# A one-core transformer block: the static orders of all engines replaced, and bn_stats taken over pairs of tiles

**Trace summary.** The page is one execution under the profiler, slowest core; times in us unless marked ns, Lnnn a source line. Parts: engine busy times, 40 slices in busy tenths (PEclk is TensorE's granted clock), DMA queues, the critical chain, the costliest instruction groups (busy, mean ns, idle before and its releaser), DMA issues.

```text
span 95.7 us, 1717 instructions
## 1 busy us (share of the span) xinstructions
PE 86.6 (91%) x463; PEld 51.7 (54%) x463; DVE 78.4 (82%) x325; ACT 80.2 (84%) x247; POOL 54.9 (57%) x71
## 2 busy tenths in 40 slices
PE   5999978999979989898999989999999999999900
PEld 1575635534526444253495466449569449869900
DVE  5389868969999999999995899999893996673480
ACT  5139899899799999999999998989899994594840
POOL 6829574196930325965799440754874489670450
PEclk9999999999999999999999999999999999999999
DMA  2858894635441303140000003030003012023115
GB/s 55 244 144 233 213 302 128 170 112 117 105 114 39 71 0 82 27 94 19 0 7 3 0 0 110 0 110 0 0 3 116 0 43 70 0 87 109 30 51 169
DMA packets 11716, 7.60 MB, mean 79 GB/s; under 512 B 806, under 2 KB 10810, under 8 KB 11706
## 3 DMA queue, kind: packets, MB, share of 16 engines
q1 hardware_dynamic: 11706, 7.49, 28.7%
HBM read 3.55 MB, written 2.10 MB: 59 GB/s over the span
## 4 chain that ended last, share of the span: by engine, by line
PE 47%; ACT 38%; DVE 3%; DMA 3%; issue 3%; SPq 1%; POOLq 1%; POOL 1%; DVEq 0%
ACT psum L510 27%; PE psum L713 15%; PE psum L763 12%; PE psum L727 5%; PE psum L660 4%; DMA x_s<-x 3%; PE psum L687 3%; PE psum L749 3%; ACT hid L486 2%; ACT h1T L480 2%; ACT cols_n L454 2%; PE psum L757 2%; ACT qk L454 2%; ACT fc L523 1%; ACT rows_n L347 1%
## 5 line engine op out<-in xcount | busy, mean ns | idle before, releaser
L444 POOL TENSOR_TENSOR rstd<-mv,half_neg 128x4 f32<-128x4 f32 (+1 forms) x36 | 34.3, 960 | 32.9 <-DVE mv L608 14.8
L510 ACT ACTIVATE psum<-psum 128x1024 f32<-128x1024 f32 (+7 forms) x48 | 36.6, 763 | 0.7 <-PE psum L732 0.5
L727 PE MATMUL psum<-rot 128*128 128x512 bf16 (+3 forms) x80 | 20.3, 348 | 2.7 <-ACT psum L510 1.0
L713 PE MATMUL psum<-cols_n,wqk 128*128 128x512 f32 (+1 forms) x36 | 16.6, 570 | 0.5 <-ACT cols_n L454 0.5
L713 PE MATMUL psum<-cols_n,w_c 128*128 128x512 f32 (+1 forms) x36 | 16.0, 558 | 0.0
L763 PEld LDWEIGHTS psum<-w_c,hid 128*128 128x128 f32 x128 | 15.6, 192 | 0.8 <-issue 0.3
L763 PE MATMUL psum<-w_c,hid 128*128 128x128 f32 x128 | 15.7, 275 | 0.0
L727 PEld LDWEIGHTS psum<-rot 128*128 128x128 bf16 x80 | 6.6, 97 | 14.2 <-ACT psum L510 5.7
L553 ACT ACTIVATE rows_n<-psum 128x128 f32<-128x128 f32 x32 | 8.4, 275 | 4.4 <-PE psum L763 4.3
L638 DVE SCALAR_TENSOR_TENSOR x_s<-psum,rstd,x 128x128 f32<-128x128 f32 x32 | 8.9, 340 | 3.1 <-POOL rstd L444 3.1
L585 DVE BATCH_NORM_STATS2 stats<-x_s 128x6 f32<-128x128 f32 x32 | 6.9, 279 | 3.4 <-DMA x_s<-x 3.4
(11 more groups left out here) (90 smaller groups left out, 135.1 us busy)
## 6 DMA issues: line engine op xcount, KB each, us to landing
x_s<-x SPq DMA_DIRECT2D x7, 256.0 KB, 3.8
rot<-qk SPq DMA_DIRECT2D x14, 128.0 KB, 2.3
out<-x_s SPq DMA_DIRECT2D x7, 256.0 KB, 2.3
table<-tables SPq DMA_DIRECT2D x3, 256.0 KB, 5.7
x_s<-x SPq DMA_DIRECT2D x2, 128.0 KB, 2.8
table<-tables SPq DMA_DIRECT2D x2, 128.0 KB, 3.0
w_f<-w SPq DMA_DIRECT2D x2, 128.0 KB, 4.6
out<-x_s SPq DMA_DIRECT2D x2, 128.0 KB, 2.0
```

What stands on the lines that cost most here:

```text
L444: ready[k].done(eng.tensor_tensor(rstd[:, g, slot[k], t], mv[:, g, slot[k], t, 1], half_neg[:, 0:tiles], ALU.pow), n)
L510: exps.done(eng.activation(bank[:, 0:width], bank[:, 0:width], ACT.Exp, scale=scale_qk, accum_out=sums[:, g, s, j:j + 1]), n, j, s)
L713: made[name].done(eng.matmul(banks.of(name, n)[:, 0:tiles * P], weight, cols_n[:, g, c], start=True, stop=True), n)
L727: mm = eng.matmul(bank[:, at:at + width], query, qk_r[:, g0 + c, 1, 0:width], start=True, stop=c < gb)
```

**Timings so far.**

| | before |
|---|---|
| time, median of 3 (lowest to highest) | 97.01 us (96.97 to 97.25) |
| the profiled execution's own time | 97.54 us |
| span of its profile | 95.7 us |
| TensorE matmul, busy | 86.6 us (91%), 463 instructions |
| TensorE weight load, busy | 51.7 us (54%) |
| VectorE, busy | 78.4 us (82%), 325 instructions |
| ScalarE, busy | 80.2 us (84%), 247 instructions |
| GpSimd, busy | 54.9 us (57%), 71 instructions |
| mean granted TensorE clock | 0.998 of full speed |

**Computes.**

```python
def _layernorm(x, axis=-1, eps=1e-05):
    m = jnp.mean(x, axis=axis, keepdims=True)
    v = jnp.var(x, axis=axis, keepdims=True)
    return (x - m) / jnp.sqrt(v + eps)

def attn(h, Wq, Wk, fc1_w, fc1_b, fc2_w, fc2_b):       # h is 2 x 2048 x 128, one head
    q = (h @ Wq.T).astype(jnp.bfloat16)
    k = (h @ Wk.T).astype(jnp.bfloat16)
    q, k = _apply_rope(q, pos, 32.0), _apply_rope(k, pos, 32.0)
    scores = jnp.einsum('bqhd,bkhd->bhqk', q, k) / HDIM ** 0.5
    exp_qk = jnp.where(causal, jnp.exp(scores), 0.0)
    o = jnp.swapaxes(exp_qk.sum(axis=-1), 1, 2)         # only the row sums are used
    o = jax.nn.relu(o @ fc1_w.T + fc1_b)                # 1 -> 16
    return o @ fc2_w.T + fc2_b                          # 16 -> 128

def ffn(x, W1, b1, W2, b2):                             # the gate always picks expert 1
    return jax.nn.relu(x @ W1[1] + b1[1]) @ W2[1] + b2[1]   # 128 -> 256 -> 128

x = x + _layernorm(attn(_layernorm(x), ...))
x = x + _layernorm(ffn(_layernorm(x), ...))
```

**Modification.** The list of steps is replaced by another: other orders, other banks, some steps on another engine. `bn_stats` reads two tiles at once, interleaved element by element, so that its even-element results are one tile's and its odd-element results the other's; one `tensor_scalar` over the unit's tiles (times 1/128, plus EPS) stands in for the `bn_aggr` of each tile. Scratch rows of `spare` are made separate. `QUARTERS` is False, so `fc2` keeps its banks. Steps counted by engine, from the two lists:

| steps | before | after |
|---|---|---|
| blank matmuls | 13 | 8 |
| `part3` with `stat3` on ScalarE / VectorE | 3 / 6 | 2 / 7 |
| `part5` with `stat5` on ScalarE / VectorE | 7 / 2 | 3 / 6 |
| `norm1` on ScalarE / VectorE / GpSimd | 3 / 0 / 4 | 1 / 2 / 4 |
| `norm4` on ScalarE / VectorE / GpSimd | 0 / 4 / 5 | 2 / 0 / 7 |
| `cos` on VectorE / GpSimd | 7 / 0 | 6 / 1 |
| `rope` on VectorE / GpSimd | 4 / 3 | 6 / 1 |
| copies of `tr1` and `trz` on ScalarE / VectorE | 13 / 5 | 11 / 7 |

```diff
--- before.py
+++ after.py
@@ -34,50 +34,53 @@
 
...
 STEPS = """
-mask.0 repeat.0 load_x.0 load_wqk.0 load_x.2 swapneg.0 load_x.1 stat1.0 blank.4 tr1.0@6 load_x.5 var1.0 +tr1.0.A
-blank.1 wqk.0@5 rstd1.0 +wqk.0.A load_b1.0 stat1.2 load_b2.0 blank.2 spread.0@4 load_table.0.0 k.0@6 +spread.0.A
-load_fc.0 tr1.1@5 stat1.1 load_table.3 q.0@3 var1.2 +tr1.1.A var1.1 +k.0.D rstd1.2 blank.1 k.1@4 b2mean.0 stat1.5
-load_x.4 q.1@5 b2.0 rstd1.1 +q.0.D fc.0@6 norm1.2.A rotk.0 load_table.0.1 rotq.0 blank.1 spread.1@2 load_table.1
...
-stat5.3.A fc2.7@5 hT.8@1 h0.6@0 stat4.5 +trz.4.A h1.6@4 rstd5.3 part3.7.A stat3.7.A +h0.6.D h0.4@3 +hT.8 rstd3.7
-var4.5 +h1.6.A out.3 fc2.8@0 rstd4.5 h1.4@2 part3.8.A stat3.8.A +h0.4.D store.3 y.6@7 norm4.5.P +h1.4.A x1.7 stat4.7
-rstd3.8 var4.7 rstd4.7 trz.5@6 x1.8 part5.6.A stat5.6.A y.4@5 +trz.5.D norm4.7.P stat4.8 rstd5.6 var4.8 h0.5@6 rstd4.8
-part5.4.A stat5.4.A out.6 trz.7@4 norm4.8.P h1.5@3 +trz.7.A +h0.5.D store.6 rstd5.4 trz.8@7 h1.7@4 +h1.5.A h0.7@6
-+trz.8.A out.4 +h1.7.A y.5@2 +h0.7.A store.4 h0.8@7 part5.5.A stat5.5.A h1.8@6 +h0.8.D y.7@5 +h1.8.D rstd5.5 y.8@7
-part5.7.A stat5.7.A out.5 rstd5.7 part5.8.A stat5.8.A out.7 store.5 rstd5.8 store.7 out.8 store.8
+mask.0 repeat.0 load_x.0 load_x.5 load_wqk.0 load_x.1 swapneg.0 load_x.2 stat1.0 blank.4 tr1.0@6 load_fc.0 var1.0
++tr1.0.A rstd1.0 load_table.0.0 stat1.5 blank.3 wqk.0@5 load_w2.0 var1.5 tr1.1@6 stat1.1 load_x.4 spread.0@4 rstd1.5
++wqk.0.A var1.1 load_x.3 +spread.0.A blank.1 q.0@0 stat1.2 +tr1.1.A load_table.0.1 k.0@3 rstd1.1 norm1.5.A q.1@6
+var1.2 load_b2.0 +k.0.D rstd1.2 fc.0@4 load_x.6 +q.0.D rotk.0 spread.1@2 load_x.7 fcmean.0 tr1.5@1 norm1.2.D
++spread.1.A load_table.1 k.1@5 +tr1.5.A rotq.0 ropek.0@3 load_table.2 tr1.2@2 w2mean.0 stat1.4 k.5@1 +tr1.2.A +k.1.D
...
+rstd4.3 exp.8.2.0 stat4.5 norm4.3.P exp.8.3.0 scores.7.0.1@4 var4.5 part5.4.D trz.6@1 rstd4.5 exp.7.0.1 scores.8.2.1@6
++trz.6.D trz.3@0 stat5.2.A exp.8.2.1 norm4.5.P stat5.4.D scores.7.1.0@4 +trz.3.D h1.6@1 exp.7.1.0 rstd5.2 sum.8
+trz.5@7 hT.8@6 h0.6@0 +trz.5.A rstd5.4 sum.7 out.2 +hT.8 hT.7@5 +h1.6.A h0.5@7 +h0.6.D +hT.7 fc2.8@3 out.4 fc2.7@5
+part3.8.A h1.5@1 stat3.8.A +h0.5.D part3.7.A store.4 y.6@2 rstd3.8 store.2 stat3.7.A +h1.5.A x1.8 rstd3.7 stat4.8
+var4.8 h1.3@7 x1.7 part5.6.A rstd4.8 h0.3@4 +h1.3.D stat5.6.A norm4.8.A y.5@6 stat4.7 var4.7 +h0.3.D rstd4.7 rstd5.6
+norm4.7.A trz.8@5 y.3@4 part5.5.A out.6 stat5.5.A +trz.8.A rstd5.5 store.6 trz.7@1 h0.8@7 part5.3.D +trz.7.A h1.8@5
++h0.8.A stat5.3.D h1.7@0 out.5 rstd5.3 +h1.8.A h0.7@3 +h1.7.A y.8@7 +h0.7.A store.5 out.3 y.7@0 part5.8.D store.3
+stat5.8.D rstd5.8 part5.7.D stat5.7.D rstd5.7 out.8 store.8 out.7 store.7
 """
 MATMUL_OF = {3: "fc2", 5: "y"}
 LETTER = {"A": "act", "D": "dve", "P": "pool"}
@@ -167,6 +170,10 @@
         for who, n in self.before[name, unit]:
             for signal in self.emptied(who):
                 signal.wait(engine, *n)
+
+
+def fc2_banks(n):
+    return BACKS[n][2] if QUARTERS else min(2, BACKS[n][2])
 
 
 def first_block(gb, s):
@@ -216,7 +223,7 @@
         b2_h = sb("b2_h", [P, 2, P], BF16)
         b2_s = sb("b2_s", [P, P], BF16)
         means = sb("means", [P, 4], F32)
-        spare = sb("spare", [P, HC, P], F32)
+        spare = sb("spare", [P, 2 + HC, P], F32)
         spread = sb("spread", [P, max(1, len(RAW)), GROUP], F32)
 
         x_s = sb("x_s", [P, n_groups, TILES, P], F32)
@@ -271,7 +278,7 @@
         def width_of(name, unit):
             if name == "scores":
                 return SEGMENTS[BACKS[unit[0]][0] % per_batch][unit[2]]
-            return min(2, BACKS[unit[0]][2]) if name == "fc2" else 1
+            return fc2_banks(unit[0]) if name == "fc2" else 1
 
         banks = Banks(psum, order, width_of, emptied)
         front_of = {(g, j): n for n, (g, j0, tiles) in enumerate(FRONTS) for j in range(j0, j0 + tiles)}
@@ -492,8 +499,35 @@
 
             if k == 5:
                 return banks.tiles("y", n)[:, j, :]
-            half = -(-BACKS[n][2] // 2)
+            half = BACKS[n][2] // fc2_banks(n)
             return banks.wide(j // half + 1, "fc2", n)[:, j // half * GROUP + j % half * P:][:, 0:P]
+
+        def results(k, n, j, count):
+
+            if k == 5:
+                return banks.tiles("y", n)[:, j:j + count, :]
+            half = BACKS[n][2] // fc2_banks(n)
+            if half == 2:
+                return banks.wide(j // half + 1, "fc2", n)[:, j // half * GROUP:][:, 0:count * P].rearrange(
+                    "p (j d) -> p j d", d=P)
+            return banks.wide(j + count, "fc2", n).rearrange("p (j d) -> p j d", d=GROUP)[:, j:j + count, 0:P]
+
+        def statistics(eng, g, k, j0, tiles, source):
+
+            if tiles == 1:
+                return eng.bn_stats(stats[:, g, slot[k], j0, 0:6], source(0, 1)[:, 0, :])
+            for j in range(0, tiles, 2):
+                ins = eng.bn_stats(stats[:, g, slot[k], j0 + j, 0:6], source(j, 2).rearrange("p j d -> p d j"))
+            return ins
+
+        def variance(eng, g, k, j0, tiles):
+
+            WAITS.until(eng, s_eps, 3)
+            if tiles == 1:
+                return eng.bn_aggr(mv[:, g, slot[k], j0, :], stats[:, g, slot[k], j0, :])
+            squares = stats[:, g, slot[k], j0:j0 + tiles, :].rearrange("p (i j) s -> p i (j s)", j=2)[:, :, 2:6:3]
+            dst = mv[:, g, slot[k], j0:j0 + tiles, 1].rearrange("p (i j) -> p i j", j=2)
+            return eng.tensor_scalar(dst, squares, 1.0 / P, EPS, ALU.mult, ALU.add)
 
         @block.scalar
         def _(eng):
@@ -525,7 +559,7 @@
                 elif name == "w2mean":
                     eng.wait_ge(l_w2, 16)
                     for h in range(HC):
-                        ins = eng.activation(spare[:, h, :], w2_f[:, h, :], ACT.Copy, scale=-1.0 / P,
+                        ins = eng.activation(spare[:, 2 + h, :], w2_f[:, h, :], ACT.Copy, scale=-1.0 / P,
                                              accum_out=means[:, h:h + 1])
                     mean_w2.done(ins, 0)
                 elif name == "w2":
@@ -535,7 +569,7 @@
                     w2_done.done(ins, 0)
                 elif name == "b2mean":
                     eng.wait_ge(l_b2, 16)
-                    mean_b2.done(eng.activation(spare[:, 0, :], b2_f[:, :], ACT.Copy, scale=-1.0 / P,
+                    mean_b2.done(eng.activation(spare[:, 1, :], b2_f[:, :], ACT.Copy, scale=-1.0 / P,
                                                 accum_out=means[:, 3:4]), 0)
                 elif name == "b2":
                     mean_b2.wait(eng, 0)
@@ -581,32 +615,23 @@
                         eng.wait_ge(l_x[n], 16)
                     else:
                         x1_done.wait(eng, n)
-                    for j in range(j0, j0 + tiles):
-                        ins = eng.bn_stats(stats[:, g, slot[k], j, 0:6], (x_s if k == 1 else x1)[:, g, j, :])
-                    parts[k].done(ins, n)
+                    src = x_s if k == 1 else x1
+                    parts[k].done(statistics(eng, g, k, j0, tiles, lambda j, count: src[:, g, j0 + j:j0 + j + count, :]), n)
                 elif name in ("var1", "var4"):
                     k = int(name[3])
                     g, j0, tiles, t, _ = unit_of(name, n)
                     parts[k].wait(eng, n)
-                    WAITS.until(eng, s_eps, 3)
-                    for j in range(j0, j0 + tiles):
-                        ins = eng.bn_aggr(mv[:, g, slot[k], j, :], stats[:, g, slot[k], j, :])
-                    var[k].done(ins, n)
+                    var[k].done(variance(eng, g, k, j0, tiles), n)
                 elif name in ("part3", "part5") and who == "dve":
                     k = int(name[4])
                     g, j0, tiles, t, _ = unit_of(name, n)
                     made[MATMUL_OF[k]].wait(eng, n)
-                    for j in range(tiles):
-                        ins = eng.bn_stats(stats[:, g, slot[k], j0 + j, 0:6], result(k, n, j))
-                    parts[k].done(ins, n)
+                    parts[k].done(statistics(eng, g, k, j0, tiles, lambda j, count: results(k, n, j, count)), n)
                 elif name in ("stat3", "stat5") and who == "dve":
                     k = int(name[4])
                     g, j0, tiles, t, _ = unit_of(name, n)
                     parts[k].wait(eng, n)
-                    WAITS.until(eng, s_eps, 3)
-                    for j in range(j0, j0 + tiles):
-                        ins = eng.bn_aggr(mv[:, g, slot[k], j, :], stats[:, g, slot[k], j, :])
-                    var[k].done(ins, n)
+                    var[k].done(variance(eng, g, k, j0, tiles), n)
                 elif name == "sin":
                     wait_table(eng, n)
                     eng.wait_ge(l_swap[n], 32)
@@ -742,7 +767,7 @@
                     banks.free(eng, name, n)
                     taken["hT"].wait(eng, n)
 
-                    half = -(-tiles // 2)
+                    half = tiles // fc2_banks(n)
                     for i in range(tiles // half):
```

(40 more changed lines are left out.)

**After the run.** New time over old: 0.9559, so faster.

| | before | after | after, again in more rounds |
|---|---|---|---|
| time, median (lowest to highest) | 97.0 us (96.97 to 97.25) | 92.72 us (92.2 to 93.45) | 92.97 us (92.58 to 93.3) |
| ratio to before, timed beside it, with its 95% interval | | 0.9559 (0.9477 to 0.964) | 0.9527 (0.9488 to 0.9566) |
| span of the profile | 95.7 us | 90.5 us | 91.2 us |
| busy: TensorE / VectorE / ScalarE / GpSimd | 86.6 / 78.4 / 80.2 / 54.9 us | 82.5 / 77.8 / 73.0 / 55.8 us | 83.3 / 77.8 / 73.2 / 55.8 us |

The kernel is faster by 4.3 us. The prediction was 1.9 us, and its range began at 93.9 us.

The account below looks back on a forecast made before the run. The prediction took TensorE to bound the kernel and summed 0.5 (stalls) + 1.1 (blank matmuls) + 0.3 (end) = 1.9 us off 97.0. It forecast 95.1 us, 93.9 to 96.4 in 8 cases of 10.

Parts of the forecast that it names:

- Little of VectorE's time is on the path: From 40 to 50 us and 70 to 80 us: VectorE busy 9.66 and 7.90 of 10.00 us, TensorE bounding the kernel.
- Only 0.5 us of TensorE's stalls come back: From 10 to 60 us, where all engines were full: TensorE stands about 3 us, of which 0.5 are regained.
- VectorE loses 20 us, and 4 come back: Statistics: bn_stats 26.8 to 20 us, bn_aggr 15.5 to 1.7; five part3 and part5 units moved from ScalarE return about 4.
- Five fewer blank matmuls are worth 1.1 us: Blank matmuls: 13, 5.5 us, become 8, so 2.1 us go; part becomes waiting at the start, leaving 1.1.
- The end is 0.3 us shorter: Behind the last y: 0.94 us of squares and addition become about 0.5, saving 0.4, less some 0.1 for out.8.
- ScalarE loses 5 to 7 us: ScalarE's work falls by 5 to 7 us, mattering only where all engines were full.
- The rival for slower: bn_stats walks interleaved tiles far slower, or reordered loads cost TensorE 3 us before first scores: 97.8 us; slower given 0.07.

**Why the gain was larger than forecast.**

The main cause: the cheaper statistics and the new list pay together and hardly alone. The statistics by pairs in the old list gave a ratio of 0.9991, the new list with a bn_stats and a bn_aggr for each tile 0.9913, both together 0.9527 to 0.9559. So 3 us or more of the 4.3 appear only when both are there: VectorE gets cheap statistics, and the list gives the freed time to other work, most of it ScalarE's. VectorE's busy time therefore hardly fell, 78.4 to 77.8 us, and ScalarE's fell from 80.2 to 73.0 us. At the old price of the statistics the new list keeps VectorE busy 84.8 us, and VectorE is then 63% of the chain of work that ended last, beside 3% in the kernel before and 11% in the changed one.

Point by point:

- **Little of VectorE's time is on the path.** Right for the old list, where 6.5 us less of VectorE's time left the kernel at 97.2 us. But it was carried over to the new list, and this is the step that failed: a share of the old order says nothing of an order that moves work onto the engine. With a bn_stats and a bn_aggr for each tile the new list keeps VectorE busy 10.00 of 10.00 us from 30 to 40 us, its chain runs through VectorE from 28.3 to 72.5 us but for 1.0 us, and the kernel takes 96.05 us.
- **Only 0.5 us of TensorE's stalls come back.** This was the mis-sized term, and it follows from the failed step. The gaps between its matmuls (the time from one start to the next, less the usual interval of that shape) fell from 12.0 to 9.0 us, 3.0 us in all: 0.2 at the start, 1.8 between 10 and 60 us, 1.0 behind 60 us. By its measure, busy time, TensorE stands 3.1 us from 10 to 60 us (46.86 us busy), by its starts 7.4. The forecast also looked for stalls up to 60 us alone, since TensorE reads as busy 10.00 of 10.00 from 70 to 80 us; yet from 70 to 75 us its starts leave 0.5 us of gaps, which the overlapping durations of its matmuls hide.
- **VectorE loses 20 us, and 4 come back.** Wrong in both numbers. The sum (26.8 to 20 us for bn_stats, 15.5 to 1.7 us for the rest) multiplied the mean duration (279 and 161 ns) by the count, but such instructions overlap: 32 bn_stats were busy 6.9 us, 216 ns each, and 64 bn_aggr 6.3 us, 98 ns each. For 96 tiles that is 20.9 and 9.5 us, not 26.8 and 15.5. The pair was sized rightly, 415 ns forecast and 421 measured, but counts 385 ns back to back (two in 0.77 us); the tensor_scalar takes 190 ns, and no run shows the 70 that it was put at. In the old list VectorE's busy time fell by 6.5 us; what came back with the new list is 5.9 us (71.9 to 77.8), of which the five units' statistics are 3.2. The Trainium skill, "VectorE: DVE Perf Modes", section on the TRN2 errata, says that VectorE pays a fixed cost for each instruction on operands in SBUF, so that many small tiles pay it each time; the trace agrees, since the second 128 elements add only 142 ns to 279, and it shows the same where the operand is in PSUM (281 and 419 ns).
- **Five fewer blank matmuls are worth 1.1 us.** The old kernel without its last five (97.79 us) had a ratio of 1.0033 (0.9992 to 1.0075): nothing. TensorE's gaps grew by as much as the blanks had taken. Nor is the price of 0.42 us each that of these five: they run at 216 ns, and the mean was made by those at the start, at 427 ns. The forecast took 2.1 us and gave back 1.0 for waiting at the start, but the gaps before 10 us did not grow (2.9 to 2.7 us). In the new list five times 216 ns, 1.1 us, are a part of the 4.1 us by which the last matmul starts earlier, so the figure agrees by luck, and whether they are gained there was not tried.
- **The end is 0.3 us shorter.** Right in the sum: from the start of the last matmul to the end of the span it is 4.6 us beside 4.9. Its two terms, 0.4 gained and 0.1 lost, both missed and cancelled. The rows that it read are those of the last pair of tiles but one. The statistics of the last pair took 0.94 us and take 0.63, so they give 0.3; and the addition for the stored result of the pair before (out.8), which the list puts between, costs nothing, since it is done at 87.38 us and the power on GpSimd that the last addition needs at 87.57.
- **ScalarE loses 5 to 7 us.** It lost 7.2 us, 7.0 in the second trace. The forecast priced it as part of the 0.5 us. With the squares and statistics of five units behind 60 us put back on ScalarE the changed kernel took 94.66 us, 1.7 to 1.9 us more: ScalarE then squares and sums the four tiles of a unit for 1.14 us between a feed-forward matmul and the exp that the next scores wait for.
- **The rival for slower: interleaved tiles are read far slower, or TensorE waits 3 us more for the reordered loads before the first scores.** Neither part came true. The second tile of a pair adds 142 ns, and back to back a pair takes 385 ns where two single ones take 432; and TensorE's gaps before 10 us fell by 0.2 us. (Waiting 3 us more would have made 98.1 us of the forecast 95.1, not the 97.8 given.)

Split further, the gain has no parts that add up. All with the statistics by pairs, the new order with the old engines took 105.6 us, the old order with the new engines 101.2 us, and the new start in front of the old rest 100.6 us. So each order goes with its own assignment of engines: that is shown for the 43 exchanged steps as a whole. Which exchanges make the gain, but for the five units' statistics, stays open, and so does what brings the 0.9% that the list has alone.

**What to carry to other kernels.**

Relief of an engine that is not on the path is worth nothing until other work is moved onto it: here 6.5 us of VectorE's time gave nothing measurable in the old order, and 7.0 us (84.8 to 77.8) gave 3 us or more in the new one. So when a change makes an operation cheaper and reorders the program as well, ask how busy each engine would be in the new assignment at the old prices. For the cost of many small instructions in a row take busy time over count, not the mean of one; and read an engine's slack from the intervals between its starts where its busy share says that it has none.

**What the runs showed of the hardware.**

The pace of TensorE doubles at the start at a time that differs between executions of the same instructions. Blank matmuls of 512 bf16 columns start 427 ns apart at first and 216 ns apart later, while the granted clock reads 1.00 in both stretches. Up to there the changed kernel and the same kernel with five late units' statistics put back on ScalarE have the same steps, yet in one the pace doubled at 4.6 us, in the other at 7.4 us. The timelines of TensorE show it at the same six projections, first in the changed kernel (start, length of the group in us), then in the other:

```profile
5.69 0.38 PE L685 MATMUL psum<-blank 128*128 128x512 bf16 x1
5.91 1.50 PE L738 MATMUL psum<-cols_n,wqk 128*128 128x256 f32 x6
```

```profile
6.54 0.63 PE L685 MATMUL psum<-blank 128*128 128x512 bf16 x1
6.96 1.69 PE L738 MATMUL psum<-cols_n,wqk 128*128 128x256 f32 x6
```

The blank takes 0.38 us in one and 0.63 us in the other, and by 15 us the second has started 1 us less of useful matmuls. The Trainium skill, "TensorE: Matmul & The Clock Gate", section "Wait — 56ns, not 53.3ns?", has back-to-back matmuls of 512 columns start 426.7 ns apart at 1.2 GHz and 215.7 ns apart at 2.4 GHz; the intervals here, 427 and 216 ns, agree with these two levels.

Later in a kernel the granted clock does show such a fall. With the new list's start in front of the old rest, the statistics of before and w1 loaded late, TensorE stood for 4.1 us, until 21.3 us, at that load, and the clock was 0.50 of full, 1.2 GHz, for the 3 us from 22 us on:

```profile
22.00:25.00 3.00, 3.00 (x9) 1.72 (x8) 2.63 (x7) 0.60 (x1) 3.00 (x3) 0.50 0.00 0
```

Matmuls of 512 fp32 columns took 1028 ns there beside 604 in the changed kernel, so that late load cost TensorE the wait and then slower matmuls as well. The clock fell in two more kernels after TensorE had stood: to 0.66 of full from 25 to 30 us, behind a wait of 2.2 us, in the one with w1 loaded earlier, and to 0.83 from 60 to 70 us, with a wait of 2.5 us in it, in the one with the new order and the old engines.
